# The last output tile in two parts of 64 positions, the first stored while the second is made

**Profiler page.** How to read it: one execution, slowest core, us unless ns; L and a number is a source line. 1 busy time by engine, 2 the same in 40 slices (tenths; PEclk the granted TensorE clock), 3 DMA queues, 4 the chain that set the end, 5 groups by cost and what they waited for, 6 DMA issues and landing times.

```text
span 741.6 us, 15540 instructions
## 1 busy us (share of the span) xinstructions
PE 701.4 (95%) x6212; PEld 691.2 (93%) x6212; DVE 507.8 (68%) x728; ACT 425.3 (57%) x628; POOL 417.2 (56%) x322
## 2 busy tenths in 40 slices
PE   1989799999999999999998999999999999999992
PEld 1979799999999999999998999999999999999992
DVE  2559958576556788887866774555557878787872
ACT  1545446546677766666675555444476666666562
POOL 1758578787799435161407787888886626161100
PEclk9999999999999999999999999999999999999996
DMA  9899928979958599898899899778693579898487
GB/s 317 242 276 339 318 85 274 311 282 368 357 181 314 186 329 351 289 350 294 291 399 373 279 346 391 285 257 337 220 373 122 171 241 350 289 346 303 167 333 300
DMA packets 132117, 215.72 MB, mean 291 GB/s; under 512 B 4496, under 2 KB 112592, under 8 KB 112592
## 3 DMA queue, kind: packets, MB, share of 16 engines
q1 hardware_dynamic: 120864, 134.95, 55.7%
q10 hardware_dynamic: 11184, 79.80, 26.8%
HBM read 135.04 MB, written 79.69 MB: 290 GB/s over the span
## 4 chain that ended last, share of the span: by engine, by line
PE 83%; DVE 7%; DMA 4%; issue 2%; SPq 1%; ACT 1%; POOL 1%; ACTq 0%
PE bank L422 30%; PE bank L408 26%; PE bank L360 13%; PE bank L375 11%; PE bank L385 4%; DVE raw L685 2%; DMA raw<-L_rec_W 2%; DVE h L676 2%; DMA slot<-r_x 2%; DVE t2p L791 1%; SPq L250 0%; SPq L217 0%; ACT spread L548 0%; POOL packed L324 0%; ACT h L542 0%
## 5 line engine op out<-in xcount | busy, mean ns | idle before, releaser
L408 PE MATMUL bank<-turned,wt 128*128 128x128 f32 x2048 | 273.9, 277 | 4.0 <-DVE h L676 2.7
L408 PEld LDWEIGHTS bank<-turned,wt 128*128 128x128 f32 x2048 | 251.4, 193 | 5.8 <-issue 2.9
L422 PE MATMUL bank<-wt,h 128*128 128x128 f32 x2048 | 246.0, 275 | 0.0
L324 POOL COPY packed<-slot 128x512 f32<-128x512 f32 x171 | 202.6, 1191 | 72.9 <-PE bank L360 49.9
L422 PEld LDWEIGHTS bank<-wt,h 128*128 128x128 f32 x2048 | 236.9, 192 | 1.4
L510 ACT ACTIVATE turned<-bank 128x512 f32<-128x512 f32 x256 | 152.1, 595 | 108.3 <-PE bank L360 108.2
L676 DVE TENSOR_TENSOR h<-bank,h 128x512 f32<-128x512 f32 x192 | 131.8, 690 | 108.3 <-PE bank L408 108.3
L520 ACT ACTIVATE wt<-bank 128x512 f32<-128x512 f32 x208 | 124.0, 597 | 134.8 <-PE bank L375 128.3
L723 DVE TENSOR_TENSOR slot<-bank,spread 128x512 f32<-128x512 f32 x224 | 154.6, 691 | 51.8 <-PE bank L422 49.4
L548 ACT ACTIVATE slot<-slot 128x1024 f32<-128x1024 f32 x112 | 115.0, 1051 | 44.3 <-DVE slot L723 44.2
L324 POOL COPY packed_third<-slot 128x512 f32<-128x512 f32 x85 | 104.1, 1225 | 55.2 <-issue 28.8
(11 more groups left out here) (54 smaller groups left out, 195.0 us busy)
## 6 DMA issues: line engine op xcount, KB each, us to landing
slot<-r_x SPq DMA_DIRECT2D x64, 1024.0 KB, 9.3
out<-slot ACTq DMA_DIRECT2D x56, 1024.0 KB, 7.8
raw<-L_rec_W SPq DMA_DIRECT2D x88, 512.0 KB, 7.5
kept_w<-wt ACTq DMA_DIRECT2D x12, 1024.0 KB, 6.8
wt<-kept_w SPq DMA_DIRECT2D x12, 1024.0 KB, 4.9
out<-spread ACTq DMA_DIRECT2D x8, 1024.0 KB, 8.8
turned<-L_rec_W SPq DMA_DIRECT2D x8, 512.0 KB, 8.0
packed<-L_rec_W SPq DMA_DIRECT2D x8, 512.0 KB, 7.8
```

The costliest lines, as they stand in the source:

```text
L324: nc.gpsimd.tensor_copy(packed_of(half, j, t, g)[:, :, :], x_tile(half, t)[:, :, g * GC:(g + 1) * GC].rearrange("p d c -> p c d")).then_in ...
L408: mm = nc.tensor.matmul(mm_bank[g % MM_BANKS][:, c * P:(c + 1) * P], wt_c[:, g * GC + c, :], turned[g % 2][:, c, :], start=True, stop=True)
L422: mm = nc.tensor.matmul(mm_bank[g % MM_BANKS][:, c * P:(c + 1) * P], h[:, g * GC + c, t * P:(t + 1) * P], wt_c[:, g * GC + c, :], start=Tr ...
```

**Timings so far.**

- time, median of 3 runs: 739.12 us (738.67 to 740.59)
- profiled execution: time / span: 743.37 us / 741.6 us
- busy share of the span: PE / PEld / DVE / ACT / POOL: 95% / 93% / 68% / 57% / 56%
- bytes moved, mean rate: 215.72 MB, 291 GB/s
- line 422, weight loads of the expand matmuls, 128x128 f32: 2048 records, mean 192 ns
- line 422, expand matmuls, 128x128 f32: 2048 records, mean 275 ns
- line 571, stores out of the last tile: 1024 KB each, 7.0 us from issue to landing (median)

**Task.**

```python
h = einsum('bdc,cid->bci', x, W1) + b1           # x: (512, 512, 64)
h = relu((h - m1) * (g1 * rsqrt(v1 + EPS)) + be1)
y = einsum('bci,cdi->bcd', h, W2) + b2
y = (y - m2) * (g2 * rsqrt(v2 + EPS)) + be2
w = sigmoid(transpose(y, (0, 2, 1)))             # out: (512, 512, 64)
```

**Modification.** The last tile is made in two parts of 64 positions (`PARTS_LAST = 2`). Each part is 8 groups of 8 channels, and a group is eight matmuls with 64 moving columns instead of four with 128, so it still fills one bank; every channel's block of `h` is loaded as weights once in each part. VectorE's add and ScalarE's sigmoid work on 64 positions and twice the channels per instruction. The first part's two pieces are stored from ScalarE's loop at group 10, behind a wait for the first part's sigmoids; the other two where all four were issued before.

```diff
--- before.py
+++ after.py
@@ -47,6 +47,7 @@
     PAIRS = C // 2
     PARTS = 3
     MM_BANKS = 4
+    PARTS_LAST = 2
     KEPT = [(0, 2), (0, 3), (1, 0)]
     SPAN = GROUPS // PIECES
     assert HALVES == 2
@@ -204,6 +205,15 @@
         def spreads(half, j, g):
             return GROUPS * j + (N_ITEMS * half + g + 1)
 
+        in_parts = (HALVES - 1, LAST_J, LAST_T)
+        DL, CL = P // PARTS_LAST, GC * PARTS_LAST
+        GROUPS_LAST = GROUPS // PARTS_LAST
+
+        def part_of(g):
+
+            part, group = g // GROUPS_LAST, g % GROUPS_LAST
+            return slice(part * DL, (part + 1) * DL), slice(group * CL, (group + 1) * CL)
+
         layer1, layer2 = (b1, g1, be1, m1, v1), (b2, g2, be2, m2, v2)
         block = ctx.enter_context(nc.Block())
 
@@ -418,10 +428,17 @@
                     if t == 0:
                         weights_ready(half, 1, k, g)
                     pe.wait_ge(group_taken, products(half, 1, k, t, g))
-                    for c in range(GC):
-                        mm = nc.tensor.matmul(mm_bank[g % MM_BANKS][:, c * P:(c + 1) * P],
-                                              h[:, g * GC + c, t * P:(t + 1) * P], wt_c[:, g * GC + c, :],
-                                              start=True, stop=True)
+                    if (half, k, t) == in_parts:
+                        ds, cs = part_of(g)
+                        for n, c in enumerate(range(cs.start, cs.stop)):
+                            mm = nc.tensor.matmul(mm_bank[g % MM_BANKS][:, n * DL:(n + 1) * DL],
+                                                  h[:, c, t * P:(t + 1) * P], wt_c[:, c, ds],
+                                                  start=True, stop=True)
+                    else:
+                        for c in range(GC):
+                            mm = nc.tensor.matmul(mm_bank[g % MM_BANKS][:, c * P:(c + 1) * P],
+                                                  h[:, g * GC + c, t * P:(t + 1) * P], wt_c[:, g * GC + c, :],
+                                                  start=True, stop=True)
                     mm.then_inc(group_made, 1)
                     between(g)
 
@@ -545,6 +562,9 @@
 
                 act.wait_ge(group_taken, products(half, 1, k, t, g) + MM_BANKS)
                 part = out_tile(half, k, t)[:, :, (g - 1) * GC:(g + 1) * GC]
+                if (half, k, t) == in_parts:
+                    ds, cs = part_of(g)
+                    part = out_tile(half, k, t)[:, ds, cs.start - CL:cs.stop]
                 nc.scalar.activation(part, part, ACT.Sigmoid).then_inc(sigm_done, 1)
 
             def turned_tile(half, j, t, turned_next, between):
@@ -580,10 +600,16 @@
                     between(g)
                     if g % 3 == 2 and g // 3 + 1 < PIECES:
                         store(half, k, 0, g // 3 + 1)
+                    if (half, k, LAST_T) == in_parts and g == GROUPS_LAST + 2:
+
+                        act.wait_ge(sigm_done, (GROUPS // 2 * TILES) * (CHUNKS * HALVES) - GROUPS // 4)
+                        for p in range(PIECES // PARTS_LAST):
+                            store(half, k, LAST_T, p)
                 output_tile(half, k, LAST_T, between_and_store)
                 if out_tile(half, k, LAST_T) is not shifts or half == HALVES - 1:
                     for p in range(PIECES):
-                        store(half, k, LAST_T, p)
+                        if (half, k, LAST_T) != in_parts or p >= PIECES // PARTS_LAST:
+                            store(half, k, LAST_T, p)
 
             def nothing(g=0):
                 pass
@@ -720,9 +746,12 @@
                     if t == 0:
                         dve.wait_ge(spread_copied, spreads(half, k, g))
                     dve.wait_ge(group_made, products(half, 1, k, t, g))
-                    nc.vector.tensor_tensor(out_tile(half, k, t)[:, :, g * GC:(g + 1) * GC],
-                                            mm_bank[g % MM_BANKS][:, :].rearrange("p (c d) -> p d c", c=GC),
-                                            shifts[:, :, g * GC:(g + 1) * GC], ALU.add).then_inc(group_taken, 1)
+                    ds, cs, channels = slice(0, P), slice(g * GC, (g + 1) * GC), GC
+                    if type(k) is int and (half, k, t) == in_parts:
+                        (ds, cs), channels = part_of(g), CL
+                    nc.vector.tensor_tensor(out_tile(half, k, t)[:, ds, cs],
+                                            mm_bank[g % MM_BANKS][:, :].rearrange("p (c d) -> p d c", c=channels),
+                                            shifts[:, ds, cs], ALU.add).then_inc(group_taken, 1)
                     if spread_next and g > 0:
 
                         dve.wait_ge(group_taken, products(half, 1, k, t, g - 1) + MM_BANKS)
```

**After the run.** New time over old: 1.0126, so slower.

| | before | after |
|---|---|---|
| time, median of 6 runs each | 740.29 us (738.67 to 742.66) | 749.15 us (748.46 to 752.32) |
| ratio | | 1.0126, 95% interval 1.0101 to 1.0151 |
| span of the profiled execution | 741.57 us | 747.54 us |
| last tile: start of the last add of the tile before it to the start of its own last add | 14.22 us | 28.46 us |
| start of the last add to the end of the span | 13.70 us | 8.67 us |

The change makes the kernel 1.26% slower. The two spans differ by 6.0 us only, because the execution after had reached its last tile 3.2 us sooner; from there on it is 9.21 us longer, close to the 8.86 us between the medians.

The account below looks back on a forecast made before the run. The prediction took PE to set the pace at the end, with the store following bare. Storing half the last tile early would end the queue 4.6 us sooner, at about 736.5 instead of 741.1 us; forecast 735.0 us, range 734 to 748.

Parts of the forecast that it names:

- two early loads with 64 moving columns: Loads early in the kernel, ending about 105 ns apart; taken as a sign that weight loads fit behind half a matmul.
- The rival: Last tile on PE: weight load, not columns, holds 112 ns; tile 28.7 us, time 748 us; slower by over 0.3% 0.32.
- Both terms: Last tile: 14.3 us more on PE, less about 5.1 us of store.
- the other case: Last tile on PE: record halves with its columns to 56 to 65 ns, tile 14.3 to 16.6 us.
- 4.6 with one rate, 410 GB/s: Store queue at the end: 8 MB from 716 us take 20.5 us, done at about 736.5 instead of 741.1 us.

**Why the prediction was wrong.**

**The main cause.** The changed kernel is slower (740.29 to 749.15 us) because in the last tile PE is held by its weight loads. Making the tile in two parts loads every 128x128 float32 block for two matmuls instead of one, and so leaves 256 records on PE instead of 128 (two for each matmul), and the step from one record to the next is 111 ns whether 128 or 64 columns move behind the load. The tile grew from 14.22 to 28.46 us, 14.24 more; the early store shortened what follows the last add from 13.70 to 8.67 us, 5.03 less; 9.21 us are left. With the weight columns halved to 64, at the same 256 records and the same 64 moving columns, the step fell from 111 to 58 ns and the tile to 15.01 us. That run shows that the step goes with the weight columns, and not with the number of instructions or a floor for short matmuls. Half the weight columns are also half the rows of output, which no run parts from the load; the load's own record, 192 ns with 128 columns and 138 with 64, points to the load.

| records of the last tile | weight columns | moving columns | ns a record | tile us |
|---|---|---|---|---|
| 128 (kernel before) | 128 | 128 | 111 | 14.22 |
| 256 (changed kernel) | 128 | 64 | 111 | 28.46 |
| 256 (half the rows left out) | 64 | 64 | 58 | 15.01 |
| 256 (half the rows left out) | 64 | 128 | 109 | 28.02 |

The step is the longer of two times that are equal at 128 and 128: in the kernel before, the load and the moving columns were balanced. So halving one of them alone wins nothing a record, and doubling the records doubles the tile.

**The step that failed.** The forecast was 735.0 us. It took a record to halve with its moving columns, to 56 to 65 ns, so that a load of 128 weight columns would hide behind half a matmul; the step stayed at 111 ns. For this it leaned on two early loads with 64 moving columns that ended about 0.1 us apart while records were longer than later. Those were loads of transposes, and for transposes the reading fits. In the kernel before, the early pair and, a few microseconds on, two groups of four with 128 moving columns (start us, us, engine, line, operation, out<-in, shapes of weights and moving data, records):

```profile
11.55 0.34 PE L434 MATMUL bank<-ident,h 64*128 64x64 f32 x1 [11.55 <-DVE h L748]
11.69 0.31 PE L435 MATMUL bank<-ident,h 64*128 64x64 f32 x1
...
20.96 1.06 PE L375 MATMUL bank<-ident,raw 128*128 128x128 f32 x4
21.81 1.06 PE L360 MATMUL bank<-ident,packed_third 128*128 128x128 f32 x4
```

The pair ends 0.11 us apart, while four transposes with 128 moving columns take 0.85 us, 0.21 us each. Both have 128 weight columns and 128 rows of output, so in transposes (a single pair, with 64 rows summed instead of 128) neither kept the step from falling with the moving columns. A float32 matmul's load is another kind. The page of before shows that a transpose's load of a float32 block of 128 columns is a shorter thing than that of a float32 matmul (line, engine, operation, shapes, records | busy us, mean ns | idle before):

```profile
L422 PEld LDWEIGHTS bank<-wt,h 128*128 128x128 f32 x2048 | 236.9, 192 | 1.4
...
L375 PEld LDWEIGHTS bank<-ident,raw 128*128 128x128 f32 x704 | 83.0, 142 | 9.5 <-DVE raw L685 9.1
```

Same shape, same type, 192 against 142 ns. The matmul's load came down to 138 ns only when it had 64 columns. The prediction had both numbers within reach and judged the longer kind by the shorter one; that is the step that failed. The difference between 192 ns at 128 columns and 138 at 64 is 54 ns for 64 columns, 0.84 ns a column; 128 of them are an estimated 108 ns, nearly the whole step. The Trainium skill, in "TensorE: Matmul & The Clock Gate", section "LDWEIGHTS (loading the stationary operand)", has the load's time grow with the columns of the weights, P / 1.2 ns; the 54 ns for 64 columns measured here agree (53 by its figure), but the 50 ns between the two kinds at the same 128 columns are not in it. Why a transpose's load is shorter no run here tried.

**The rival.** The prediction named this case as its strongest rival, at 748 us: 14.3 us more on PE, 5.1 less of store. It gave 0.32 to a time slower by over 0.3%, where this case lies, and 0.52 to a faster one. Both terms came out, 14.24 and 5.03 us. The time lies 1.2 us above the range because the range ended at the rival's own middle, worked out from a median of 739.12 us for the kernel before that six runs put at 740.29. The rival's mechanism and its sum were right; the forecast followed the other case.

**The store.** That half of the last tile's store can go out while PE works was right. With the early store alone, PE's 128 records as before and the values landing in wrong places, the kernel took 737.25 us against 740.55 (the median of 11 runs of the kernel before; ratio 0.9963, interval 0.9939 to 0.9987): 3.3 us, where the prediction had summed 4.6 with one rate, 410 GB/s, up to the end. The trace has 3.12 us from the start of the tile to the end. The 8 MB of the last two tiles then follow each other without a gap and end 4.1 us earlier at full rate, and another 1.1 us go to a trickle of 30 GB/s behind them. In the changed kernel the store gave 5.0 us because PE was so late that the queue had run dry. With the two parts alone and all four stores at the end, the kernel took 755.01 us, the tile 28.47 us and what follows 13.7 us, as before. The other parts of the change cost nothing that can be seen: with adds and sigmoids on 64 positions but PE's 128 records as before, the tile took 14.23 us.

**What to carry to other kernels.**

Before a matmul is cut along its moving side, ask what the weight load costs by itself: cutting repeats every load, and where the load already fills the step, as here at 128 weight columns, a cut in two doubles the time of that stretch (14.22 to 28.46 us). Judge a load by the rows of its own kind (type, columns, matmul or transpose), and take a difference between two kinds of the same shape as a warning. An early store is worth what it takes off the end of the queue, so count the bytes that are still queued ahead of it, and keep the range as wide as the rival case, not up to its middle.

**What was not expected of the hardware.**

- A float32 matmul of 128 weight columns and 128 moving columns is bound from both sides: 111 ns a record with either side halved or not (111 and 109 ns), 58 ns with both halved.
- The load's record is 192 ns for 128 columns and 138 ns for 64 in float32 matmuls, but 142 ns for 128 columns in float32 transposes.
- A burst of stores can end in a trickle: 30 GB/s for 1.1 us behind 417 GB/s with the early store alone, and none behind the last four stores of the kernel before, which has one of 25 and 6 GB/s behind the stores of the tile before. So it isn't the early store alone that brings it; what makes it was not tried.
